# The residual h enters y by a transpose of h^T in PSUM, and the output bias by the copies of h^T

## The edit

y of a tile is now a transpose of `hT` into PSUM, onto which qT x M accumulates. `hT` is copied from PSUM with a bias column `lift` (1 + centred output bias). The bias of the weights is folded through the mean of a row of `hT`, which is `lift`'s mean, 1/128 of a row's sum (`mean`, `off_lift`); the column of ones of h stands beside its 128 columns, and the key matrix reads columns 1 to 128. The 1 that `lift` adds to y is taken off in ScalarE's square and in VectorE's product with gamma. `back`, its product and its copy are gone. The orders of the engines are the same except for what is added and removed. One helper for x1 that no unit used is gone too, with its semaphores.

```diff
             def first_masks():
                 nc.gpsimd.memset(minus_half[:], -0.5)
-                nc.gpsimd.memset(norm_sb[:, :, D - 1:D], 1.0)
                 link(nc.gpsimd.memset(ident[:], 0.0))
                 link(nc.gpsimd.affine_select(out=ident[:], in_=ident[:], compare_op=ALU.not_equal, fill=1.0, base=0,
                                              pattern=[[-1, P]], channel_multiplier=1))
-                nc.gpsimd.memset(last_row[:], 0.0).then_inc(ident_set, 1)
-                link(nc.gpsimd.affine_select(out=off_last[:], in_=ident[:], compare_op=ALU.not_equal, fill=-1.0,
-                                             base=1 - D, pattern=[[0, P]], channel_multiplier=1))
-                nc.gpsimd.affine_select(out=off_last[:], in_=off_last[:], compare_op=ALU.not_equal, fill=0.0,
-                                        base=2 * (1 - D), pattern=[[1, P]], channel_multiplier=1)
+                nc.gpsimd.tensor_scalar(centre[:], ident[:], 1.0, -1.0 / D, ALU.mult, ALU.add).then_inc(centre_set, 1)
+                nc.gpsimd.memset(mean[:], 1.0 / D).then_inc(mean_set, 1)
+                nc.gpsimd.memset(norm_sb[:, :, D:D + 1], 1.0)
+
+            def value_masks():
+                link(nc.gpsimd.memset(off_first[:], 0.0))
+                link(nc.gpsimd.affine_select(out=off_first[:], in_=off_first[:], compare_op=ALU.not_equal, fill=1.0, base=-1,
+                                             pattern=[[-1, P]], channel_multiplier=1))
+                link(nc.gpsimd.affine_select(out=off_first[:], in_=off_first[:], compare_op=ALU.not_equal, fill=-1.0, base=0,
+                                             pattern=[[0, P]], channel_multiplier=1))
+                nc.gpsimd.memset(off_first[:, D - 1:D], 0.0)
+                link(nc.gpsimd.memset(last_row[:], 0.0))
                 nc.gpsimd.memset(last_row[:, D - 1:D], 1.0).then_inc(fold_set, 1)
...
             first_masks()
+            value_masks()
             rank_counts()
             first_roots(0)
             first_roots(1)
             roots1(0)
             rank_masks()
             roots1(1)
-            back_masks()
...
+            act.dma_start(bo_sb[:], bo.unsqueeze(1)).then_inc(bo_in, 16)
...
-            def copy_back():
-                act.wait_ge(back_full, 1)
-                nc.scalar.copy(back[:], bank_of(("rp", 0))[:, 0:P]).then_inc(back_set, 1)
...
             def first_copy(h):
                 act.wait_ge(first_h_full, h + 1)
-                nc.scalar.copy(hT[:, 0, 2 * P * h:2 * P * h + 2 * P], bank_of(("hf", h))[:, 0:2 * P]).then_inc(first_hT, 1)
+                if h == 0:
+                    act.wait_ge(lift_set, 2)
+                nc.scalar.activation(hT[:, 0, 2 * P * h:2 * P * h + 2 * P], bank_of(("hf", h))[:, 0:2 * P], ACT.Identity,
+                                     bias=lift[:, 0:1]).then_inc(first_hT, 1)
 
             def copy_hT(u):
                 act.wait_ge(h_full, u)
-                nc.scalar.copy(hT[:, u], bank_of(("h", u))).then_inc(hT_done, 1)
+                nc.scalar.activation(hT[:, u], bank_of(("h", u)), ACT.Identity, bias=lift[:, 0:1]).then_inc(hT_done, 1)
...
-                    last = nc.scalar.activation(norm_sb[:, n], bank_of(("y", u))[:, t * P:(t + 1) * P], ACT.Square,
-                                                accum_out=y_sq[:, n:n + 1])
+                    last = nc.scalar.activation(norm_sb[:, n, 0:D], bank_of(("y", u))[:, t * P:(t + 1) * P], ACT.Square,
+                                                bias=-1.0, accum_out=y_sq[:, n:n + 1])
...
+            def lift_by_bo():
+                dve.wait_ge(lift_full, 1)
+                o = bank_of(("c", 0))[:, 0:1]
+                nc.vector.tensor_scalar(lift_mean[:], o, 1.0, 1.0 / D, ALU.add, ALU.mult).then_inc(lift_set, 1)
+                nc.vector.tensor_scalar(lift[:], o, 1.0, None, ALU.add).then_inc(lift_set, 1)
+                dve.wait_ge(lift_set, 1)
+                nc.vector.tensor_scalar(off_lift[:], ident[:], lift_mean[:, 0:1], None, ALU.subtract).then_inc(off_lift_set, 1)
...
-                nc.vector.tensor_tensor(tiles(bank_of(("y", u))), tiles(bank_of(("y", u))),
-                                        gamma_sb[:].unsqueeze(1).to_broadcast([P, TH, D]), ALU.mult).then_inc(yg_done, 1)
...
+                nc.vector.scalar_tensor_tensor(out=tiles(bank_of(("y", u))), in0=tiles(bank_of(("y", u))), scalar=-1.0,
+                                               in1=gamma_sb[:].unsqueeze(1).to_broadcast([P, TH, D]), op0=ALU.add,
+                                               op1=ALU.mult).then_inc(yg_done, 1)
...
             first_stats(0)
             first_stats(1)
             bn_x(1)
+            lift_by_bo()
             first_normalise(0)
             first_normalise(1)
...
+            def lift_column():
+                pe.wait_ge(centre_set, 1)
+                pe.wait_ge(bo_in, 16)
+                nc.tensor.matmul(take(("c", 0))[:, 0:1], centre[:], bo_sb[:], start=True, stop=True).then_inc(lift_full, 1)
+
             def fold_qk():
 
-                pe.wait_ge(fold_set, 1)
+                pe.wait_ge(mean_set, 1)
                 pe.wait_ge(dve_const, 1)
+                pe.wait_ge(bias_in, 16 * 3)
+                o = take(("wp", 0))[:, 0:2 * P]
+                nc.tensor.matmul(o, mean[:], bias_rows[:, 0:2 * P], start=True, stop=False)
                 pe.wait_ge(qk_in, 16 * 2)
-                o = take(("wp", 0))[:, 0:2 * P]
-                nc.tensor.matmul(o, off_last[:], w_sb[:, 0:2 * P], start=True, stop=False)
-                pe.wait_ge(bias_in, 16 * 3)
-                nc.tensor.matmul(o, last_row[:], bias_rows[:, 0:2 * P], start=False, stop=True).then_inc(qk_full, 1)
+                pe.wait_ge(off_lift_set, 1)
+                nc.tensor.matmul(o, off_lift[:], w_sb[:, 0:2 * P], start=False, stop=True).then_inc(qk_full, 1)
...
-                nc.tensor.matmul(o, off_last[:], w_sb[:, 2 * P:3 * P], start=True, stop=False)
+                nc.tensor.matmul(o, off_first[:], w_sb[:, 2 * P:3 * P], start=True, stop=False)
                 nc.tensor.matmul(o, last_row[:], bias_rows[:, 2 * P:3 * P], start=False, stop=True).then_inc(wv_full, 1)
-
-            def fold_back():
-
-                pe.wait_ge(bo_room, 2)
-                pe.wait_ge(bo_in, 16)
-                nc.tensor.matmul(take(("rp", 0))[:, 0:P], off_bo[:], centre[:], start=True, stop=True).then_inc(back_full, 1)
...
-                    last = nc.tensor.matmul(o[:, 0:P], norm_sb[:, TH * u + t % TH], k_sb[:, u, t % TH],
+                    last = nc.tensor.matmul(o[:, 0:P], norm_sb[:, TH * u + t % TH, 1:D + 1], k_sb[:, u, t % TH],
                                             start=(t == 0), stop=(t == T - 1))
                 last.then_inc(hk_full, 1)
...
-                if u == 0:
-                    pe.wait_ge(back_set, 1)
                 for t in range(TH):
                     o = y[:, t * P:(t + 1) * P]
-                    nc.tensor.matmul(o, qT[:, u, t * P:(t + 1) * P], M_sb[:, b], start=True, stop=False)
-                    last = nc.tensor.matmul(o, hT[:, u, t * P:(t + 1) * P], back[:], start=False, stop=True)
+                    nc.tensor.matmul(o, hT[:, u, t * P:(t + 1) * P], ident[:], is_transpose=True, start=True, stop=False)
+                    last = nc.tensor.matmul(o, qT[:, u, t * P:(t + 1) * P], M_sb[:, b], start=False, stop=True)
                 last.then_inc(y_full, 1)
...
             busy_start()
+            lift_column()
             fold_qk()
             first_transpose(0)
             first_transpose(1)
```

More of the change, by code:

```diff
@@ L46, in preln_linear_attention_mod_ffn @@
     KEYS_BY = "PDPDPDPD"
-    X1_BY = "DDDDDDDD"
     NORM3 = "LLLLLLLL"
@@ L72, in preln_linear_attention_mod_ffn @@
         xb_sb = sb("xb_sb", [P, B * T, D])
-        norm_sb = sb("norm_sb", [P, B * T, D])
+        norm_sb = sb("norm_sb", [P, B * T, D + 1])
         hT = sb("hT", [P, U, HW])
@@ L115, in preln_linear_attention_mod_ffn @@
         centre = sb("centre", [P, P])
-        off_last = sb("off_last", [P, P])
-        off_bo = sb("off_bo", [P, P])
+        off_first = sb("off_first", [P, P])
+        off_lift = sb("off_lift", [P, P])
+        mean = sb("mean", [P, P])
+        bo_sb = sb("bo_sb", [P, 1])
+        lift, lift_mean = sb("lift", [P, 1]), sb("lift_mean", [P, 1])
         last_row = sb("last_row", [P, P])
@@ L134, in preln_linear_attention_mod_ffn @@
         bias_rows = sb("bias_rows", [P, 3 * P])
-        back = sb("back", [P, P])
         idle16 = sb("idle16", [P, HW], BF16)
@@ L147, in preln_linear_attention_mod_ffn @@
         idle_set, bias_zero, dve_const = sem("idle_set"), sem("bias_zero"), sem("dve_const")
-        ident_set, fold_set, bo_room, mask_set, rank_set = (sem("ident_set"), sem("fold_set"), sem("bo_room"),
-                                                            sem("mask_set"), sem("rank_set"))
+        fold_set, centre_set, mask_set, rank_set = sem("fold_set"), sem("centre_set"), sem("mask_set"), sem("rank_set")
```

(78 more changed lines are left out.)

1 line of the change is left out of this document (removed), and 4 rows, old and new, of the table BANK_USES.

## The program it belongs to

```python
def reference(x, Wq, bq, Wk, bk, Wv, bv, Wo, bo, gamma, beta, w_router, w_block):   # x: 4 x 1024 x 128, fp32
    h = layernorm(x, eps=1e-5)
    q, k, v = (split_heads(h @ W + b) for W, b in ((Wq, bq), (Wk, bk), (Wv, bv)))     # 16 heads of 8
    q, k = elu(q) + 1, elu(k) + 1
    k = k / sqrt(sum(k * k, -1) + 1e-6)
    out = merge_heads((q @ k.T) @ v) @ Wo + bo
    y = h + out
    x1 = x + (y - mean(y)) / sqrt(var(y) + 1e-6) * gamma + beta
    n = layernorm(x1, eps=1e-5)
    top = top_k(n @ w_router, 768 of 1024 tokens of each batch)
    return x1 + n.at[top].set(gelu(n[top] @ w_block))
```

## The kernel as it stood

| what | before |
|---|---|
| median of 3 runs | 88.51 us (88.4 to 88.62) |
| span of the profiled execution | 86.4 us |
| busy: PE, DVE, ACT, POOL | 76.8, 74.3, 72.3, 55.4 us |
| chain that ended last, by engine | ACT 41%, PE 29%, POOL 16%, issue 5%, DVE 4% |
| PE busy in 37.5 to 54 us | 15.98 of 16.5 us |
| POOL busy in 37.5 to 54 us | 14.83 of 16.5 us |
| PE busy in 54 to 62 us | 7.93 of 8 us |
| PE busy in 62 to 75 us | 12.88 of 13 us |
| ACT copy of h^T, 128x512 (L588) | mean 585 ns |
| ACT exp of q, 128x512 (L592) | mean 611 ns |

### Profiler output for the unedited kernel

One profiled execution on the slowest core, in us unless ns is written; L12 is line 12 of the kernel. 1 busy time (PEld: TensorE's weight loads), 2 busy tenths in 40 slices (PEclk: granted clock), 3 DMA queues, 4 the chain that ended last, 5 costly groups with the idle time before them and its releaser, 6 DMA issues.

```text
span 86.4 us, 2431 instructions
## 1 busy us (share of the span) xinstructions
PE 76.8 (89%) x791; PEld 64.5 (75%) x791; DVE 74.3 (86%) x255; ACT 72.3 (84%) x253; POOL 55.4 (64%) x108
## 2 busy tenths in 40 slices
PE   4999978999999999999989999999999999977300
PEld 1357635959797998899979999898888888856200
DVE  4369999999999999899895998998979887999970
ACT  5284799999999999998995999767799878799940
POOL 5879686098980837359998898987866994030000
PEclk9999999999999999999999999999999985555555
DMA  0988967930899949400493000070070299949984
GB/s 6 286 249 268 379 238 222 404 106 11 93 141 124 131 50 145 56 0 0 54 145 44 0 8 0 1 124 0 11 119 2 42 175 181 191 117 196 337 313 163
DMA packets 9793, 11.09 MB, mean 128 GB/s; under 512 B 947, under 2 KB 6454, under 8 KB 9782
## 3 DMA queue, kind: packets, MB, share of 16 engines
q0 software_dynamic: 5312, 4.20, 36.3%
q1 hardware_dynamic: 4032, 6.49, 21.9%
q10 hardware_dynamic: 438, 0.26, 1.0%
HBM read 4.66 MB, written 2.10 MB: 78 GB/s over the span
## 4 chain that ended last, share of the span: by engine, by line
ACT 41%; PE 29%; POOL 16%; issue 5%; DVE 4%; DVEq 1%; ACTq 0%; POOLq 0%
ACT norm_sb L697 8%; PE bank L1418 7%; POOL r L445 6%; PE bank L1267 6%; ACT rise_by L678 6%; PE bank L1399 6%; ACT exp_k L596 5%; POOL r L461 5%; ACT k_sb L600 4%; ACT exp_q L592 4%; ACT norm_sb L578 4%; ACT hT L588 3%; PE bank L1431 3%; ACT norm_sb L628 3%; POOL xb_sb L429 2%
## 5 line engine op out<-in xcount | busy, mean ns | idle before, releaser
L697 ACT ACTIVATE norm_sb<-xb_sb,shift,gain 128x128 f32<-128x128 f32 x32 | 13.2, 481 | 0.1
L1376 PE MATMUL bank<-M_sb,qT 128*128 128x128 f32 x64 | 12.5, 277 | 0.0
L1377 PE MATMUL bank<-back,hT 128*128 128x128 f32 x64 | 12.4, 275 | 0.0
L483 POOL DMA_DIRECT2D x_sb<-xb_sb x8 | 7.7, 1298 | 4.7 <-ACT x_sb L652 4.7
L1418 PE MATMUL bank<-ones,reach 128*16 128x1 bf16 x256 | 9.9, 164 | 0.3
L955 DVE SCALAR_TENSOR_TENSOR xb_sb<-bank,r,xb_sb 128x128 f32<-128x128 f32 x32 | 9.0, 342 | 1.3 <-issue 1.3
L652 ACT ACTIVATE x_sb<-bank,r 128x128 f32<-128x128 f32 x32 | 9.6, 369 | 0.2
L1376 PEld LDWEIGHTS bank<-M_sb,qT 128*128 128x128 f32 x64 | 9.7, 192 | 0.0
L628 ACT ACTIVATE norm_sb<-bank 128x128 f32<-128x128 f32 x32 | 8.5, 287 | 1.5 <-PE bank L1377 1.3
L1377 PEld LDWEIGHTS bank<-back,hT 128*128 128x128 f32 x64 | 9.7, 192 | 0.0
L1399 PE MATMUL bank<-wz_c,hT 128*128 128x129 f32 x64 | 9.7, 286 | 0.0
(11 more groups left out here) (151 smaller groups left out, 214.3 us busy)
## 6 DMA issues: line engine op xcount, KB each, us to landing
xb_sb<-in_L_attn_x_dram SPq DMA_DIRECT2D x4, 512.0 KB, 5.0
xb_sb<-beta_sb POOLq DMA_DIRECT2D x4, 512.0 KB, 6.5
x_sb<-xb_sb POOLq DMA_DIRECT2D x8, 256.0 KB, 4.7
x_sb<-in_L_attn_x_dram SPq DMA_DIRECT2D x7, 256.0 KB, 5.8
out_dram<-x_sb SPq DMA_DIRECT2D x7, 256.0 KB, 2.1
x_sb<-in_L_attn_x_dram SPq DMA_DIRECT2D x2, 128.0 KB, 2.7
out_dram<-x_sb SPq DMA_DIRECT2D x1, 128.0 KB, 1.9
out_dram<-x_sb ACTq DMA_DIRECT2D x1, 128.0 KB, 1.9
```

Source lines behind the costliest of these rows:

```text
L697: last = nc.scalar.activation(norm_sb[:, t], xb_sb[:, t], ACT.Identity, bias=shift3[:, t:t + 1], scale=gain3[:, t:t + 1])
L1376: nc.tensor.matmul(o, qT[:, u, t * P:(t + 1) * P], M_sb[:, b], start=True, stop=False)
L1377: last = nc.tensor.matmul(o, hT[:, u, t * P:(t + 1) * P], back[:], start=False, stop=True)
```

## Forecast, written ahead of the run

The order of work waited for, not one engine's total, was taken to set the end: ScalarE, GpSimd, TensorE, then ScalarE. Start +0.7, copies +0.2, `back` -0.15, y -0.44 gave +0.3 us: 88.8 us, between 87.6 and 89.7 us.

## Timing with the edit

The kernel now needs 0.51% more time.

The changed kernel took 89.06 us (median of 20 runs) against 88.63 us for the kernel before, run beside it 20 times. The ratio is 1.0051, with a 95% interval of 1.0032 to 1.0070: slower by 0.45 us (0.28 to 0.62 us). The profiled execution of the changed kernel has a span of 87.3 us.

The account below looks back on a forecast made before the run.

Parts of the forecast that it names:

- the last y's four tiles: Only these four tiles of y lie in TensorE's part of the chain; transposes replacing second products there gain 0.44 us.
- the rival: ScalarE's and VectorE's order closes up behind earlier y tiles, half of TensorE's 3.5 us counts: about 87.5 us; chance of faster 0.32.
- The copies: ScalarE's eight and a half copies of h^T become activations with a bias column, 26 ns more each: about +0.2 us.
- The start: VectorE's first normalisation waits for the product of centre and output bias, two columns and a matrix: about 0.7 us later.
- The copy of `back`: This copy falls off ScalarE's part of the chain: -0.15 us.

## Review

### Why the prediction was right in its direction, and which term was off

**The outcome.** The forecast was a loss of 0.3 us, made of a gain on TensorE and of losses on ScalarE and at the start. The measured loss is 0.45 us (0.28 to 0.62 us). Going by steps from the kernel before to the changed one, each by the ratio of its runs to the kernel before (88.6 us):

| step | ratio after the step | difference |
|---|---|---|
| only the second product of y becomes a transpose | 0.9918 | -0.73 us |
| masks, folds and wider h of the change, copy of `back` gone (constant `lift`, copies plain) | 0.9937 | +0.17 us |
| copies of h^T with a bias column | 1.0006 | +0.61 us |
| one 0.74 us fill back in front of GpSimd's first roots | 1.0017 | +0.10 us |
| the load of the output bias in front of Wk | 1.0014 | -0.03 us |
| product of centre and bias, and the columns made of it | 1.0051 | +0.33 us |

The main cause of the loss is the bias column in ScalarE's nine copies of h^T: taken out of the changed kernel alone it was worth 0.67 us and turned the loss into a small gain (ratio 0.9975, 0.9960 to 0.9991). Second comes the new start as a whole. The changed kernel with plain copies is 0.51 us slower than the kernel with the transposes alone (0.9975 against 0.9918, 0.9892 to 0.9944), and what lies between these two is the start's work, with the copy of `back` gone. So -0.73 + 0.51 + 0.67 = +0.45 us. Within the start, the product of centre and bias with the dependence on it was worth 0.33 us when it was taken away alone. The steps of 0.17, 0.10 and 0.03 us are within the intervals of their ratios, and none is established by itself.

The traces bear out the two larger parts. From ScalarE's second exp of the keys to its squares of the second y the chain takes 23.49 to 23.52 us in the four kernels with the bias column and transposes, and 22.94 and 22.96 us in the two with plain copies and the changed start. From those squares to the last norm sums it takes 41.91 to 41.96 us in all seven kernels with the transposes and 42.47 us in the kernel before.

**What bounds the kernel.** The forecast said that the engines are about equally full, and that the chain decides: ScalarE to 37.4 us, GpSimd to 53.2 us, TensorE to 74.5 us, then ScalarE. That held. With the second product made a transpose and nothing else changed, the kernel gained 0.73 us (0.50 to 0.96 us) of the 3.5 us that TensorE's work shrank by (busy 73.4 instead of 76.8 us). In the traces the part from ScalarE's second squares of y to the last norm sums shrank by 0.52 us (42.47 to 41.95 us), against a forecast of 0.44 us for the last y's four tiles. The rest of the 0.73 us lay ahead of the second y in that execution, whose first normalisation began 0.2 us earlier with nothing changed there. So the rival, that half of the 3.5 us arrives at the end, did not hold. In the changed kernel part of the saving shows as TensorE's waits: for GpSimd's keys 1.3 instead of 0.5 us, and 0.8 us for VectorE's first search step.

**The copies, the term that was mis-sized.** The forecast put them at +0.2 us, as it took the cost of the bias column from an exp of the same shape, 26 ns over a copy. That exp has an immediate bias (611 ns), and the new copy has a column (691 ns). Against the plain copies it is 691 to 585 ns for 128x512 and 482 to 382 ns for 128x256, 0.10 us each, and 0.67 us in the time. The profile before had nearer rows, ScalarE's groups of 128x128 (mean ns after the busy us):

```profile
L697 ACT ACTIVATE norm_sb<-xb_sb,shift,gain 128x128 f32<-128x128 f32 x32 | 13.2, 481 | 0.1
...
L652 ACT ACTIVATE x_sb<-bank,r 128x128 f32<-128x128 f32 x32 | 9.6, 369 | 0.2
...
L628 ACT ACTIVATE norm_sb<-bank 128x128 f32<-128x128 f32 x32 | 8.5, 287 | 1.5 <-PE bank L1377 1.3
```

Two columns (`shift`, `gain`) 481 ns, one column (`r`) 369 ns, none 287 ns: 82 and 112 ns a column, though the functions differ as well. When the last group got an immediate bias in the changed kernel, it took 294 ns, 7 ns more. The Trainium skill, "ScalarE: Activation LUTs", section "What ACT_TABLE_LOAD costs", puts each [128,1] operand of an activation at about 93 ns more, at any length. By that page the copy would have come to 585 + 93 = 678 ns, an estimate; the measured 691 ns agrees within 13 ns.

**The start.** The forecast was +0.7 us, all of it for the wait of the first normalisation for the product and the columns. As a size this is near: the start as a whole cost 0.51 us with the copy of `back` already taken off, so about 0.66 us without that (an estimate, by its 0.15 us in the chain). As a mechanism it is one part of several. The product and the wait for it, taken away alone, were worth 0.33 us. In the profiled execution the normalisation began 1.20 us later, and only 0.37 us of that were the three operations on VectorE; 0.83 us were a later arrival of the second unit of x, whose statistics stand ahead of them. At the same time TensorE's first product of the weights' biases waited for their load and began at 6.67 us. In the three executions with the new load of the output bias, the statistics of that unit began at 5.53 to 6.18 us and this product at 6.03 to 6.67 us; without it, with the rest of the start changed, at 5.05 to 5.46 us and 5.54 to 5.92 us. What this load costs in the changed kernel stays open: it was taken away only where `lift` was a constant, and there the time did not change (1.0014 and 1.0017). With both the product and the load gone, GpSimd's second root ended at 6.94 us, in the kernel before at 5.85 us, behind the added masks. With one fill taken from ahead of the roots as well, the next unit's normalisation took 1.98 us and its transposes began at 9.87 us, no earlier than the 9.78 us without this move. The forecast named one line and missed the others that end close behind it, so taking one away uncovers the next.

How much of the start is left once the product and the load are gone and the fill is moved is open too. Between the kernel with the transposes alone and the kernel with such a start and plain copies, the ratios say 0.17 us (0.9918 and 0.9937), but the median span in the profiler grew by 0.55 us, from 85.75 to 86.3 us. The time less the span is 2.1 us on average in the first and 1.9 us in the second, and no run shows what that difference is.

**The copy of `back`.** Its 0.15 us are gone from ScalarE's chain, as forecast. No kernel tried it alone.

The misses partly cancel. The copies cost 0.47 us more than forecast, the transposes gave 0.29 us more (0.73 against 0.44 us, of which the chain bears out 0.52 us), and the start with the copy of `back` cost 0.51 us against 0.55 us. That the total came within 0.15 us of the forecast is partly luck, for the copies alone would have put it 0.47 us off.

### What to carry to other kernels

When work leaves one engine at the price of longer operations on another, take the price from a row with the same kind of operands, not only of the same shape: here a 128x512 activation with a bias column took 80 ns more than one with an immediate bias and 106 ns more than a plain copy, and nine of them, six in the chain of waits, took back 0.67 of the 0.73 us that 32 transposes gave. A saving on a full engine is worth what its share of the chain shrinks by (0.5 to 0.7 us of 3.5 us here). A value made at the start must be checked against every engine that prepares it: the product, the columns and the masks each stood in a different engine's order, and the load of the value stood ahead of other loads.

### What the runs showed of the hardware beyond what was expected

**A load of 128 elements of 4 bytes ahead of the others.** The changed kernel's load of the output bias as a column moves 0.5 KB, but Wk, issued behind it, needed longer to land. The issues by line, in the changed kernel:

```profile
w_sb<-in_L_attn_Wk_dram ACTq DMA_DIRECT2D x1, 64.0 KB, 4.6
...
bo_sb<-in_L_attn_bo_dram ACTq DMA_DIRECT2D x1, 0.5 KB, 2.7
```

and with constant lift and without that load:

```profile
w_sb<-in_L_attn_Wk_dram ACTq DMA_DIRECT2D x1, 64.0 KB, 3.2
```

Two of the kernels with constant `lift` differ in this load alone: Wk took 4.0 us from issue to landing with it and 3.2 us without it, and the statistics of the second unit of x began at 5.53 and 5.05 us. Over all profiled executions Wk took 4.0 to 4.6 us in the three with the load and 2.9 to 3.4 us in the five without it at this place; the statistics began at 5.53 to 6.18 us with it and at 5.05 to 5.46 us without it. The time did not show it where GpSimd was last.

**A transpose that opens an accumulation.** An fp32 transpose into PSUM, with a product added onto it, ran without a gap in the chain: 0.11 us and 0.22 us a tile, at a granted clock of 1.00 in 54 to 62 us.
